# Two-layer cross-attention on one core: the first batch's set-up in another order

## The chip, the cores and the metric

The kernel runs on one core of a Trainium2 chip. The metric is the device time of one execution in microseconds; the runs shown are three, and their median counts. "TensorE" is the matmul engine (PE in the profile), "VectorE" DVE, "ScalarE" ACT, "GpSimd" POOL and "SyncE" SP; PEld stands for TensorE's weight loads.

## What is computed

Eight batches of 56 query rows of width 512 attend in two layers to the same context of 1500 rows of width 512, with 32 heads of 16 channels.

```
Q = (x @ Wq.T + bq);  K = (ctx @ Wk.T + bk);  V = (ctx @ Wv.T + bv)
attn = softmax(where(mask, Q K^T / sqrt(16), -inf));  y = attn V @ Wo.T + bo
x = layernorm(x + y) * g + b                       # layer 0
z = layernorm(x) * gamma + beta;  Q = z @ Wq1.T    # layer 1: K = V = ctx itself
out = x + softmax(mask(Q ctx^T / 4)) ctx @ Wout.T
```

All inputs and outputs are float32.

## The kernel before

The work is cut into 64 units: a layer, a quarter of the channels (128 of 512, 8 heads) and a batch. A list written out by hand (`START`, `first_units`, `turn_of`, `last_units`) says in which order TensorE does the parts of units and the jobs between them; the other engines walk the same list. The jobs are K(n, b), a key tile (128 channels by 500 positions), V(j, b), a value tile (125 positions by 512 channels), "R", a round of row maxima, and the queries, sums and output projections. `Banks` numbers the jobs in order and gives them two PSUM banks in turn, so a job waits until the job two places ahead of it has been read (`take_bank`).

Products of float32 precision are made from two parts: a rounded part (`_hi`, type fp32r) and the remainder (`_lo`), with three matmuls for one: hi·hi, hi·lo, lo·hi (lines 662 and 676). So the context (`xt_hi`, `xt_lo`), Wk (`wk_hi`, `wk_lo`) and Wv (`wv_hi`, `wv_lo`) each have to be split before the first tile. The context comes in four parts of 128 channels (k = 0 to 3), each split in four pieces of 375 columns (`PARTS` = 4): ScalarE casts (L912), VectorE subtracts (L1055).

The first batch's set-up before the change, engine by engine:

- SyncE (L403 to L428) issues all transfers: Wq0 and xT first, then Wv0 from memory to memory (`w_dram`), masks, eight small constants, context parts 0 and 1, then behind a wait for the copy the load of Wv0 into `wv_lo`, the copy of Wk0, context parts 2 and 3, the copy of the second batch's context (3 MB, L418), and behind another wait the load of Wk0 into `wk_lo` (L420). Later (L497 to L524) bias, masks, Wo0, x, the queries out to memory (L507) and, after a wait, those of batch 0 back (L509), then the split context out (L513 to L515) and the first loads of layer 1.
- TensorE (L849 to L862) makes the queries of all batches first, four tiles of plain float32 matmuls (L853), then waits for the fills and the split of Wv, then walks `START`: V0 to V5, K0 to K2, six pairs of a value tile and a round R, K3. Then comes `turn(0)` and unit 0.
- ScalarE (L902 to L919) evicts a query tile and casts a context part in turn, casts Wk as a whole (L914), then evicts the tiles of `START` in order (L890, L875).
- VectorE (L1025 to L1066) fills constants with memsets, makes the mask rows, splits Wv as a whole between parts 1 and 2 (L1049, L1051), subtracts the context pieces, splits the queries that came back from memory (L1020 to L1023), then the tiles of `START`.
- GpSimd (L1178 to L1185) makes `wk_lo` from Wk (L1181), spreads the first queries (L1175, L1176) and adds the bias to x.

```
START = [V(j, 0) for j in range(6)] + [K(0, 0), K(1, 0), K(2, 0)] + [x for j in range(6, J) for x in (V(j, 0), "R")] + [K(3, 0)]
raw_wq0 = a_flat[:, 0:KT * H].rearrange("p (k n) -> p k n", k=KT)
```

`a_flat` is the part of the tile `vals` that holds the values of layer 1 later; `e_raw` is the part that holds the raw context first and the value tiles afterwards. The profile therefore names Wq, x and the raw context all `vals`.

Of the kernel before, what the change touches and what calls it, by code (L numbers as in the profile page):

```python
# [78 lines left out]
START = [V(j, 0) for j in range(6)] + [K(0, 0), K(1, 0), K(2, 0)] + [x for j in range(6, J) for x in (V(j, 0), "R")] + [K(3, 0)]  # L79
# [69 lines left out]
class Banks:  # L149
# [3 lines left out]
    def __init__(self):  # L153
        jobs = [("Q", ct) for ct in range(KT)] + [x for x in START if x != "R"] + [("turn", 0)]
# [56 lines left out]
def cross_attention(nc, x, xT, ctx, ctxT, mask0, mask1, mask0T, mask1T,  # L211
# [4 lines left out]
    with stack:  # L216
# [71 lines left out]
        w_dram = nc.dram_tensor("weights", [2, H, H], F32, kind="Internal").ap()  # L288

        s_consts = sem("s_consts")  # L290
        s_q0w = sem("s_q0w")
        s_wcopy = sem("s_wcopy")
        s_wv = sem("s_wv")
# [25 lines left out]
        s_wv_split = sem("s_wv_split")  # L319
# [57 lines left out]
        raw_wq0 = a_flat[:, 0:KT * H].rearrange("p (k n) -> p k n", k=KT)  # L377
        xT_sb = wo[:, :, :].rearrange("p k n -> p (k n)")[:, 0:KT * B * S].rearrange("p (k n) -> p k n", k=KT)
# [23 lines left out]
        def _(sp):  # L402
            by_rows = lambda w: w.rearrange("(k p) n -> p k n", p=P)  # L403
            sp.dma_start(raw_wq0, by_rows(Wq0T)).then_inc(s_q0w, 16)
            sp.dma_start(xT_sb, by_rows(xT)).then_inc(s_q0w, 16)
            sp.dma_start(w_dram[0], Wv0T).then_inc(s_wcopy, 16)
# [50 lines left out]
            def load_q0(b):  # L457

                sp.wait_ge(s_blk, 2 * (AT[0, 3, b - 1] + 1))
                sp.dma_start(q_lo[0][:, :, :], q0_dram[:, :, b * S:(b + 1) * S]).then_inc(s_q0in, 16)  # L460
# [45 lines left out]
            sp.wait_ge(s_free_act, KT)  # L506
# [133 lines left out]
        def _(pe):  # L640
# [26 lines left out]
            def project_value(key):  # L667
# [5 lines left out]
                for k in range(KT):  # L673
                    if j == b == 0:
                        pe.wait_ge(s_split_lo, (k + 1) * PARTS)
# [135 lines left out]
            def behind(u, g, tokens, r):  # L811
                for x in tokens:
# [19 lines left out]
                    elif x[0] == "out":  # L832
                        output(x)
# [431 lines left out]
```

## Time and profile before

| | us |
|---|---|
| three runs | 1543.25, 1543.79, 1544.99 |
| median | 1543.79 |
| the profiled execution: its time | 1546.18 |
| the profiled execution: its span | 1544.4 |
| TensorE busy | 1486.3 |
| VectorE busy | 908.1 |
| GpSimd busy | 680.4 |
| ScalarE busy | 585.4 |

The span runs from the first to the last instruction of the profiled execution; the execution's own time is a little longer. The mean granted clock of TensorE over the span was 0.976 of full speed (2.4 GHz; the lower level is 1.2 GHz, shown as 0.50). Busy times of one engine are unions, so they can't exceed the span. In slices of 20 us TensorE is busy 11.26 and 11.30 us of the first two, and the whole of nearly all later ones.

### The profile page before, as it was taken

The numbers are of one execution on the slowest core, as the hardware profiler recorded it, in microseconds if no ns is written. First come the engines' busy times: TensorE is split into PE (matmuls) and PEld (weight loads), VectorE is DVE, ScalarE is ACT, GpSimd is POOL, SyncE is SP. The second block draws the span as 40 slices with busy tenths as digits, with TensorE's granted clock in tenths as the row PEclk, the third lists the DMA queues.
The fourth block names the chain that finished last, engine by engine and source line by source line (L and its number), as shares of the span: only waits on it lengthen the run. The fifth ranks groups of instructions, "written<-read, shape, count | busy, mean of one in ns | idle before, by whom it ended". The sixth has DMA issues, their size and how long they took to land.

```text
span 1544.4 us, 42586 instructions
## 1 busy us (share of the span) xinstructions
PE 1486.3 (96%) x18048; PEld 1148.9 (74%) x18048; DVE 908.1 (59%) x2292; ACT 585.4 (38%) x1194; POOL 680.4 (44%) x662
## 2 busy tenths in 40 slices
PE   5998999999999999999999999999999999999897
PEld 3776777877787777777777777777777877787775
DVE  4255535677356763568536783568636686366663
ACT  3233313443244433444334442344334443343233
POOL 0234223563346532465335552456325563356464
PEclk9999889999999999999999999999999999999798
DMA  9644431335413552145702556134711456012220
GB/s 338 235 149 164 170 113 70 115 127 196 169 62 115 193 210 101 61 145 181 268 27 90 172 196 222 52 115 141 240 54 61 145 166 228 1 62 83 93 79 25
DMA packets 117289, 209.66 MB, mean 136 GB/s; under 512 B 9724, under 2 KB 90492, under 8 KB 116508
## 3 DMA queue, kind: packets, MB, share of 16 engines
q1 hardware_dynamic: 116988, 206.60, 39.2%
q8 instruction: 143, 2.34, 0.7%
q14 instruction: 46, 0.38, 0.1%
q10 hardware_dynamic: 112, 0.34, 0.1%
HBM read 153.96 MB, written 76.57 MB: 149 GB/s over the span
## 4 chain that ended last, share of the span: by engine, by line
PE 90%; DVE 5%; DMA 3%; issue 1%; ACT 1%; POOL 0%; POOLq 0%; SPq 0%; ACTq 0%; DVEq 0%
PE sc_ps L741 23%; PE job_ps L664 18%; PE job_ps L677 18%; PE pv_ps L762 12%; PE max_ps L701 11%; PE job_ps L777 4%; PE job_ps L807 2%; PE job_ps L789 2%; DVE max_ps L979 2%; DVE xt_lo L966 1%; DMA wk_lo<-weights 1%; DMA weights<-in_Wk0T_dram 1%; DMA weights<-in_Wv0T_dram 1%; PE job_ps L707 0%; DVE norm L1087 0%
## 5 line engine op out<-in xcount | busy, mean ns | idle before, releaser
L979 DVE CUSTOM_DVE_ANT_0 max_ps<-max_ps,bias_row 112x500 f32<-112x500 f32 x768 | 506.9, 701 | 346.6 <-PE max_ps L701 345.8
L935 ACT ACTIVATE probs<-sc_ps 125x448 f32<-125x448 f32 x768 | 380.5, 542 | 414.5 <-PE sc_ps L741 378.1
L1199 POOL TENSOR_TENSOR acc<-acc,probs 125x448 f32<-125x448 f32 x384 | 442.7, 1178 | 124.1 <-ACT probs L935 124.1
L1199 POOL TENSOR_TENSOR acc<-probs 125x448 f32<-125x448 f32 x128 | 147.3, 1171 | 369.8 <-ACT probs L935 369.8
L741 PE MATMUL sc_ps<-max_rows,max_keys 64*125 64x224 f32 x1536 | 230.3, 272 | 2.0 <-DVE max_rows L991 1.5
L762 PE MATMUL pv_ps<-probs,vals 125*32 125x112 f32 x6144 | 230.1, 267 | 1.7 <-issue 1.1
L741 PEld LDWEIGHTS sc_ps<-max_rows,max_keys 64*125 64x125 f32 x1536 | 175.8, 188 | 6.4 <-issue 2.2
L677 PE MATMUL job_ps<-wv_hi,xt_hi 128*125 128x512 f32 x384 | 162.9, 424 | 8.7 <-ACT vals L890 5.5
L762 PEld LDWEIGHTS pv_ps<-probs,vals 125*32 125x32 f32 x6144 | 135.9, 110 | 46.7 <-issue 2.9
L664 PE MATMUL job_ps<-xt_hi,wk_hi 128*128 128x500 f32 x384 | 158.9, 414 | 4.2 <-DVE xt_lo L966 4.2
L875 ACT ACTIVATE key_hi<-job_ps,cols 128x500 fp32r<-128x500 f32 x96 | 65.1, 678 | 247.1 <-PE job_ps L664 189.8
L890 ACT ACTIVATE vals<-job_ps 125x512 f32<-125x512 f32 x96 | 57.1, 597 | 253.8 <-PE job_ps L677 253.8
L677 PE MATMUL job_ps<-wv_lo,xt_hi 128*125 128x512 f32 x384 | 153.2, 399 | 0.0
L677 PE MATMUL job_ps<-wv_hi,xt_lo 128*125 128x512 f32 x384 | 153.2, 399 | 0.0
L664 PE MATMUL job_ps<-xt_lo,wk_hi 128*128 128x500 f32 x384 | 150.1, 391 | 0.0
L664 PE MATMUL job_ps<-xt_hi,wk_lo 128*128 128x500 f32 x384 | 149.8, 390 | 0.0
L1175 POOL TENSOR_TENSOR blk_hi<-q_hi,hmask 128x224 fp32r<-128x224 f32 x64 | 37.5, 586 | 249.0 <-PE sc_ps L741 214.0
L741 PE MATMUL sc_ps<-blk_hi,key_hi 64*125 64x224 f32 x768 | 130.2, 294 | 1.7 <-issue 1.7
L741 PE MATMUL sc_ps<-blk_hi,key_lo 64*125 64x224 f32 x792 | 124.7, 273 | 0.0
L741 PE MATMUL sc_ps<-blk_lo,key_hi 64*125 64x224 f32 x768 | 120.0, 271 | 0.0
L741 PE MATMUL sc_ps<-blk_hi,mem_hi 64*125 64x224 f32 x672 | 112.0, 289 | 0.0
L979 DVE DVE_READ_ACCUMULATOR2_ANT chunk_max<- 112x1 f32 x768 | 108.4, 141 | 0.0
(92 smaller groups left out, 2372.3 us busy)
## 6 DMA issues: line engine op xcount, KB each, us to landing
vals<-in_ctx_dram SPq DMA_DIRECT2D x32, 750.0 KB
context_turned<-in_ctxT_dram SPq DMA_DIRECT2D x7, 3000.0 KB, 17.2
mem_hi<-context_hi SPq DMA_DIRECT2D x28, 750.0 KB, 6.7
xt_lo<-context_turned SPq DMA_DIRECT2D x21, 1000.0 KB, 5.2
context_hi<-xt_hi SPq DMA_DIRECT2D x21, 1000.0 KB, 4.2
context_lo<-xt_lo SPq DMA_DIRECT2D x21, 1000.0 KB, 7.7
mem_lo<-context_lo SPq DMA_DIRECT2D x27, 750.0 KB, 4.5
wo<-in_Wo0T_dram SPq DMA_DIRECT2D x8, 1024.0 KB, 8.1
```

The costliest lines, as they stand in the source:

```text
L664: mm = pe.matmul(bank[:, 0:CW], x, y, start=k == 0 and m == 0, stop=k == KT - 1 and m == 2)
L677: mm = pe.matmul(bank[0:TP, :], x, y, start=k == 0 and m == 0, stop=k == KT - 1 and m == 2)
L701: pe.matmul(max_ps[h][0:PW, 0:CW], q2, keys[rows_of(h), c * CW:(c + 1) * CW], start=True, stop=True).then_inc(s_max, 1)
L741: mm = pe.matmul(sc_ps[(n + h) % SC][0:TP, jj * WH:(jj + 1) * WH], x[rows_of(h), :], y[rows_of(h), :], start=m == 0 and (jj == 0 or len(pa ...
L762: mm = pe.matmul(pv_ps[CG * p:CG * p + CG, 0:PW], vals[0:TP, v0, :], tile_of(n + h)[:, jj, q * PW:(q + 1) * PW], start=j == 0, stop=j == J ...
L777: mm = pe.matmul(bank[CG * p:CG * p + CG, 0:PW], vals[0:TP, ONES, :], x[h][:, jj, q * PW:(q + 1) * PW], start=n == 0 and jj == 0, stop=n = ...
L875: nc.scalar.activation(key_hi[:, ct % 2, c * CW:(c + 1) * CW], job_ps[banks.slot(key)][:, 0:CW], ACT.Identity, bias=cols[:, 1, ct:ct + 1]) ...
L890: nc.scalar.activation(e_flat[0:TP, j * H:(j + 1) * H], job_ps[banks.slot(key)][0:TP, :], ACT.Copy).then_inc(s_free_act, 1)
L935: nc.scalar.activation(tile_of(n).rearrange("p j c -> p (j c)"), sc_ps[n % SC][0:TP, 0:W], ACT.Exp).then_inc(s_exp, 1)
L979: nc.vector.tensor_tensor_reduce(out=bank, in0=bank, in1=bias_row[:, layer, c * CW:(c + 1) * CW], scale=1.0, scalar=FLOOR, op0=ALU.add, op ...
L1175: nc.gpsimd.tensor_tensor(blk_hi[:, par(u), :, :], q_hi[layer][:, ct, :].bitcast(F32).unsqueeze(1).to_broadcast(shape), m, ALU.mult).then_ ...
L1199: nc.gpsimd.tensor_tensor(acc[0:TP, h, :], first, probs[0:TP, n % RING * W:(n % RING + 1) * W], ALU.add).then_inc(s_acc, 1)
```

## The change

The set-up of the first batch is put in another order, and three buffers change their place:

- Wv0 and Wk0 are loaded straight from the inputs, Wv0 by parts beside the context's parts into `wo`, Wk0 into the place that held Wq0 (`raw_wk`). `w_dram` and the two copies through it are gone.
- ScalarE casts Wv by parts in front of the context pieces of the same part, GpSimd subtracts `wv_lo` by parts, and VectorE takes over the subtraction of `wk_lo`.
- The queries are no longer the first of TensorE's jobs: they come behind V0 to V4 and are members of `START`. Wq0 is loaded into `wo` once `wv_lo` is done, xT into `a_flat` once `wk_lo` is done.
- VectorE's fills, mask rows and constants come behind the splits; `s_fill` is awaited by TensorE behind `START` instead of ahead of it.
- The first batch's queries are taken from `q0_all` directly; the trip through memory remains for the other batches.
- The copy of the second context is issued behind the queries' way out to memory (`copy_ctx(1)`).

```diff
-START = [V(j, 0) for j in range(6)] + [K(0, 0), K(1, 0), K(2, 0)] + [x for j in range(6, J) for x in (V(j, 0), "R")] + [K(3, 0)]
+START = [V(j, 0) for j in range(5)] + [("Q", ct) for ct in range(KT)] + [V(5, 0), K(0, 0), K(1, 0), K(2, 0)] + [x for j in range(6, J) for x in (V(j, 0), "R")] + [K(3, 0)]
...
-        raw_wq0 = a_flat[:, 0:KT * H].rearrange("p (k n) -> p k n", k=KT)
-        xT_sb = wo[:, :, :].rearrange("p k n -> p (k n)")[:, 0:KT * B * S].rearrange("p (k n) -> p k n", k=KT)
+        raw_wk = a_flat[:, 0:KT * H].rearrange("p (k n) -> p k n", k=KT)
+        xT_sb = a_flat[:, 0:KT * B * S].rearrange("p (k n) -> p k n", k=KT)
...
-            sp.dma_start(raw_wq0, by_rows(Wq0T)).then_inc(s_q0w, 16)
-            sp.dma_start(xT_sb, by_rows(xT)).then_inc(s_q0w, 16)
-            sp.dma_start(w_dram[0], Wv0T).then_inc(s_wcopy, 16)
+            for k in range(KT):
+                sp.dma_start(e_raw[:, k, :], ctxT[0, k * P:(k + 1) * P, :]).then_inc(s_first[k], 16)
+                sp.dma_start(wo[:, k, :], Wv0T[k * P:(k + 1) * P, :]).then_inc(s_first[k], 16)
+            sp.dma_start(raw_wk, by_rows(Wk0T)).then_inc(s_wk, 16)
...
-            for k in range(KT):
-                sp.dma_start(e_raw[:, k, :], ctxT[0, k * P:(k + 1) * P, :]).then_inc(s_first[k], 16)
-                if k == 1:
-                    sp.wait_ge(s_wcopy, 16)
-                    sp.dma_start(wv_lo[:, :, :].bitcast(F32), by_rows(w_dram[0])).then_inc(s_wv, 16)
-                    sp.dma_start(w_dram[1], Wk0T).then_inc(s_wcopy, 16)
-            sp.dma_start(ctx_dram[1], ctxT[1]).then_inc(s_ctx, 16)
-            sp.wait_ge(s_wcopy, 32)
-            sp.dma_start(wk_lo[:, :, :].bitcast(F32), by_rows(w_dram[1])).then_inc(s_wk, 16)
+            sp.wait_ge(s_wv_lo, KT)
+            sp.dma_start(wo[:, :, :], by_rows(Wq0T)).then_inc(s_wq, 16)
+            sp.wait_ge(s_wk_lo, 1)
+            sp.dma_start(xT_sb, by_rows(xT)).then_inc(s_xT, 16)
...
-            sp.wait_ge(s_free_act, KT)
+            sp.wait_ge(s_free_act, banks.freed(("Q", KT - 1)))
             sp.dma_start(q0_dram, q0_all).then_inc(s_q0out, 16)
-            sp.wait_ge(s_q0out, 16)
-            sp.dma_start(q_lo[0][:, :, :], q0_dram[:, :, 0:S]).then_inc(s_q0in, 16)
+            copy_ctx(1)
...
+            def queries0(key):
+                _, ct = key
+                if ct == 0:
+                    pe.wait_ge(s_wq, 16)
+                    pe.wait_ge(s_xT, 16)
+                bank = take_bank(key)
+                for k in range(KT):
+                    mm = pe.matmul(bank[:, 0:B * S], wo[:, k, ct * P:(ct + 1) * P], xT_sb[:, k, :], start=k == 0, stop=k == KT - 1)
+                mm.then_inc(s_job, 1)
...
+            behind(-1, 0, START, 0)
             pe.wait_ge(s_fill, FILLS)
-            pe.wait_ge(s_wv_split, 2)
-            behind(-1, 0, START, 0)
...
             for k in range(KT):
-                act.wait_ge(s_first[k], 16)
+                act.wait_ge(s_first[k], 32)
+                nc.scalar.activation(wv_hi[:, k, :], wo[:, k, :], ACT.Copy).then_inc(s_wv_hi, 1)
                 for n in range(PARTS):
                     t = slice(n * PT, (n + 1) * PT)
                     nc.scalar.activation(xt_hi[:, k, t], e_raw[:, k, t], ACT.Copy).then_inc(s_split_hi, 1)
             act.wait_ge(s_wk, 16)
-            nc.scalar.activation(wk_hi[:, :, :], wk_lo[:, :, :].bitcast(F32), ACT.Copy).then_inc(s_wk_hi, 1)
+            nc.scalar.activation(wk_hi[:, :, :], raw_wk, ACT.Copy).then_inc(s_wk_hi, 1)
...
+            for k in range(KT):
+                for n in range(PARTS):
+                    t = slice(n * PT, (n + 1) * PT)
+                    dve.wait_ge(s_split_hi, k * PARTS + n + 1)
+                    nc.vector.tensor_tensor(xt_lo[:, k, t], e_raw[:, k, t], xt_hi[:, k, t].bitcast(F32), ALU.subtract).then_inc(s_split_lo, 1)
+            dve.wait_ge(s_wk_hi, 1)
+            nc.vector.tensor_tensor(wk_lo[:, :, :], raw_wk, wk_hi[:, :, :].bitcast(F32), ALU.subtract).then_inc(s_wk_lo, 1)
...
+            for k in range(KT):
+                pool.wait_ge(s_wv_hi, k + 1)
+                nc.gpsimd.tensor_tensor(wv_lo[:, k, :], wo[:, k, :], wv_hi[:, k, :].bitcast(F32), ALU.subtract).then_inc(s_wv_lo, 1)
             pool.wait_ge(s_consts, CONSTS)
             pool.wait_ge(s_fill, FILLS)
-            pool.wait_ge(s_wk_hi, 1)
-            nc.gpsimd.tensor_tensor(wk_lo[:, :, :], wk_lo[:, :, :].bitcast(F32), wk_hi[:, :, :].bitcast(F32), ALU.subtract).then_inc(s_wk_lo, 1)
             spread_queries(0)
```

## Rows read from the trace of the kernel before

**Rows 1.** The page: the span, TensorE's busy time, and the chain that ended last by engine.
```profile
span 1544.4 us, 42586 instructions
...
PE 1486.3 (96%) x18048; PEld 1148.9 (74%) x18048; DVE 908.1 (59%) x2292; ACT 585.4 (38%) x1194; POOL 680.4 (44%) x662
...
PE 90%; DVE 5%; DMA 3%; issue 1%; ACT 1%; POOL 0%; POOLq 0%; SPq 0%; ACTq 0%; DVEq 0%
```

**Rows 2.** The chain of waits from the start: start us, us, what.
```profile
0.73 0.47 SPq L404
...
1.78 9.60 DMA weights<-in_Wv0T_dram
...
11.83 9.92 DMA weights<-in_Wk0T_dram
...
21.77 14.81 DMA wk_lo<-weights
...
36.60 1.91 ACT wk_hi L914
38.51 0.49 ACT vals L890
...
39.05 12.90 PE job_ps L677 x48
```

**Rows 3.** TensorE in order of time: the queries, V2's first matmul, V5's first matmul.
```profile
8.74 13.69 PE L853 MATMUL job_ps<-wo,vals 128*128 128x448 f32 x32 [8.74 <-DMA wo<-in_xT_dram]
...
39.05 0.79 PE L677 MATMUL job_ps<-wv_hi,xt_hi 128*125 128x512 f32 x1 [5.52 <-ACT vals L890]
...
49.00 0.39 PE L677 MATMUL job_ps<-wv_hi,xt_hi 128*125 128x512 f32 x1
```

**Rows 4.** TensorE by stretches (V2, V3, V4): from:to and length, busy us, clock, DMA.
```profile
39.05:43.42 4.37, 4.37 (x12) 3.44 (x13) 0.63 0.52 125
43.42:46.22 2.80, 2.80 (x14) 2.23 (x12) 1.00 1.13 385
46.22:49.00 2.78, 2.78 (x13) 2.22 (x12) 1.00 0.92 283
```

**Rows 5.** Transfers issued in the first 110 us: count, KB, us to landing.
```profile
vals<-in_Wq0T_dram SPq DMA_DIRECT2D x1, 1024.0 KB, 5.6
```

**Rows 6.** The four context parts of L413: time from issue to landing.
```profile
DMA to landing us min/median/max: 7.3/9.5/12.2
```

**Rows 7.** Context parts 2 and 3 moving alone: ScalarE busy, clock, DMA share, GB/s.
```profile
20.00:23.50 3.50, 0.10 (x1) 1.00 0.93 381
```

**Rows 8.** ScalarE until 39 us, the groups: busy us, mean ns, idle before.
```profile
L912 ACT ACTIVATE xt_hi<-vals 128x375 fp32r<-128x375 f32 x16 | 6.9, 506 | 3.4 <-DMA vals<-in_ctxT_dram 3.4
...
L906 ACT ACT_TABLE_LOAD x1 | 1.3, 1283 | 13.5 <-PE job_ps L853 13.5
```

**Rows 9.** VectorE, then GpSimd, in order of time during the set-up.
```profile
9.55 0.06 DVE L1036 MEMSET pair_of<- 32x1 f32 x1
...
21.13 2.29 DVE L1051 TENSOR_TENSOR wv_lo<-wv_lo,wv_hi 128x2048 fp32r<-128x2048 f32 x1
24.09 1.93 DVE L1055 TENSOR_TENSOR xt_lo<-vals,xt_hi 128x375 fp32r<-128x375 f32 x4 [0.67 <-ACT xt_hi L912]
...
38.68 4.56 POOL L1181 TENSOR_TENSOR wk_lo<-wk_lo,wk_hi 128x2048 fp32r<-128x2048 f32 x1 [38.24 <-ACT wk_hi L914]
```

**Rows 10.** VectorE's subtractions alone and beside GpSimd; GpSimd's additions beside them and alone.
```profile
145.66 1.26 DVE L966 TENSOR_TENSOR xt_lo<-xt_lo,xt_hi 128x500 fp32r<-128x500 f32 x2
...
161.89 2.35 DVE L966 TENSOR_TENSOR xt_lo<-xt_lo,xt_hi 128x500 fp32r<-128x500 f32 x2 [1.12 <-ACT xt_hi L882]
...
160.99 2.71 POOL L1199 TENSOR_TENSOR acc<-probs 125x448 f32<-125x448 f32 x2 [9.68 <-ACT probs L935]
...
178.64 2.25 POOL L1199 TENSOR_TENSOR acc<-acc,probs 125x448 f32<-125x448 f32 x2 [2.28 <-ACT probs L935]
```

**Rows 11.** SyncE's issues in order of time, the last of the first set and the next.
```profile
97.59 0.43 SPq L439 DMA_DIRECT2D mem_hi<-context_hi  x1
123.21 0.58 SPq L460 DMA_DIRECT2D q_lo<-queries  x1
```

More of the change, by code:

```diff
@@ L153, in __init__ @@
     def __init__(self):
-        jobs = [("Q", ct) for ct in range(KT)] + [x for x in START if x != "R"] + [("turn", 0)]
+        jobs = [x for x in START if x != "R"] + [("turn", 0)]
         for u, groups in enumerate(AFTER):
@@ L287, in cross_attention @@
         x1_dram = nc.dram_tensor("between_layers", [B, S, H], F32, kind="Internal").ap()
-        w_dram = nc.dram_tensor("weights", [2, H, H], F32, kind="Internal").ap()
         s_consts = sem("s_consts")
-        s_q0w = sem("s_q0w")
-        s_wcopy = sem("s_wcopy")
-        s_wv = sem("s_wv")
+        s_wq = sem("s_wq")
+        s_xT = sem("s_xT")
         s_wk = sem("s_wk")
@@ L847, in unit @@
                     turn(u + 1)
-            pe.wait_ge(s_q0w, 32)
-            for ct in range(KT):
-                bank = take_bank(("Q", ct))
-                for k in range(KT):
-                    mm = pe.matmul(bank[:, 0:B * S], raw_wq0[:, k, ct * P:(ct + 1) * P], xT_sb[:, k, :], start=k == 0, stop=k == KT - 1)
-                mm.then_inc(s_job, 1)
+            behind(-1, 0, START, 0)
             pe.wait_ge(s_fill, FILLS)
-            pe.wait_ge(s_wv_split, 2)
-            behind(-1, 0, START, 0)
             turn(0)
@@ L919, in _ @@
                     key_hi_part(x)
+                elif x[0] == "Q":
+                    act.wait_ge(s_job, banks.done(x))
+                    nc.scalar.activation(q0_all[:, x[1], :], job_ps[banks.slot(x)][:, 0:B * S], ACT.Identity,
+                                         bias=cols[:, 0, x[1]:x[1] + 1], scale=SCALE).then_inc(s_free_act, 1)
             pieces = 0
@@ L1036, in _ @@
                 nc.vector.memset(pair_of[quarter, p % PR:p % PR + 1], 1.0).then_inc(s_fill, 1)
-            dve.wait_ge(s_maskin, 32)
-            for layer in range(2):
-                nc.vector.tensor_scalar(bias_bf[:, layer, :], mask_rows[layer], 0.0, MASKED, ALU.is_equal, ALU.mult).then_inc(s_mask, 1)
-                nc.vector.tensor_scalar(bias_f[:, layer, :], mask_rows[layer], 0.0, MASKED, ALU.is_equal, ALU.mult).then_inc(s_mask, 1)
-            dve.wait_ge(s_consts, CONSTS)
-            nc.vector.tensor_copy(ident_r[:, :], ident_sb).then_inc(s_fill, 1)
-            nc.vector.tensor_tensor(hmask[:, 0:HG], hmask[:, 0:HG], hmask[:, HG:HU], ALU.add).then_inc(s_fill, 1)
-            nc.vector.tensor_scalar(cols[:, 0, :], bq_raw[:, :], SCALE, None, ALU.mult).then_inc(s_bq, 1)
-            for k in range(KT):
-                if k == 2:
-                    dve.wait_ge(s_wv, 16)
-                    nc.vector.tensor_copy(wv_hi[:, :, :], wv_lo[:, :, :].bitcast(F32)).then_inc(s_wv_split, 1)
-                    dve.wait_ge(s_wv_split, 1)
-                    nc.vector.tensor_tensor(wv_lo[:, :, :], wv_lo[:, :, :].bitcast(F32), wv_hi[:, :, :].bitcast(F32), ALU.subtract).then_inc(s_wv_split, 1)
-                for n in range(PARTS):
-                    t = slice(n * PT, (n + 1) * PT)
-                    dve.wait_ge(s_split_hi, k * PARTS + n + 1)
-                    nc.vector.tensor_tensor(xt_lo[:, k, t], e_raw[:, k, t], xt_hi[:, k, t].bitcast(F32), ALU.subtract).then_inc(s_split_lo, 1)
-            queries0(0)
             r = 0
@@ L1064, in _ @@
                     key_lo_part(x)
+                elif x == ("Q", KT - 1):
+                    queries0(0)
             set_rows(0)
```

34 lines of the change are left out of this document (25 added, 9 removed).

## The prediction

> **What bounds the kernel now.** I read the page first. TensorE is busy in 96% of the span and the chain that ended last is 90% TensorE [rows 1], so the time is a sum of TensorE work plus the places where that engine waits. A change of the first batch's set-up can only move the moment from which TensorE runs through. The second view is therefore the start of the chain of waits. There it is not TensorE that stands, but three transfers in a row: Wv0 is copied from memory to memory (9.60 us), then Wk0 (9.92 us), then Wk0 is read into `wk_lo` (14.81 us). After them come one ScalarE cast of Wk (1.91 us) and one eviction of a value tile, and only at 39.05 us does TensorE start the third value tile; from there on it runs through [rows 2]. So the first 39 us hold four query tiles and two value tiles, and a hole of 5.52 us in front of the third.
>
> The mark for the comparison is the start of V(5, 0). Everything behind it (V5, the keys K0 to K2, the pairs of V and R, K3, unit 0) has the same order in both kernels, and its start now is 49.00 us: V2 starts at 39.05, V2 takes 4.37 us, V3 and V4 take 2.80 and 2.78 [rows 3, 4]. The question is when V5 starts afterwards.
>
> **The change part by part.**
>
> *Arrival of the data.* Before, Wq is issued at 0.73 us and its 1.05 MB land 5.6 us later, at 6.3 [rows 2, 5]. Now the first two issues are context part 0 (0.77 MB) and Wv part 0 (0.26 MB), 1.03 MB together, so I take 6.3 us as well. The other end is the shortest landing of a context part behind others, 7.3 us [rows 6], which gives 8.0 us. The next parts follow at the rate of the stretch in which two context parts moved alone, 381 GB/s [rows 7]: 1.03 MB in 2.7 us, so parts 1 to 3 land at 9.0, 11.7 and 14.4 us, and Wk (1.05 MB) at 17.1. The two memory-to-memory copies are gone, and the 3 MB copy of the second context no longer stands ahead of Wk; each of these is on the old chain.
>
> *ScalarE.* Its first instruction now needs part 0 and begins with the table load of 1.28 us, which waited for its first input before, too [rows 8]: 7.6 us. For each part it then casts Wv (512 columns) and four context pieces. The context takes 1.72 us a part (6.9 us for 16). The Wv cast lies between 0.51 us for 375 columns and 1.91 us for 2048 [rows 2, 8]: by a straight line 0.62 us, in a row about 0.55. That is 2.27 us a part, so ScalarE ends part 3 at 16.7 us. Wk has landed at 17.1, its cast ends at 19.0 and V0 is evicted at 19.6.
>
> *VectorE and GpSimd.* VectorE subtracts four context pieces a part, 1.93 us, 7.7 us in all [rows 9]. GpSimd now makes `wv_lo`, a quarter of the 2048 columns that took it 4.56 us: 1.14 us a part, 4.6 us in all [rows 9]. If both ran freely, VectorE would end 0.55 us behind ScalarE, at 17.2 us. The trace says that they don't. Two VectorE subtractions of this kind (500 columns, both inputs in SBUF) take 1.26 us with GpSimd idle; beside two GpSimd additions they take 2.35 us, and these additions 2.71 us where two others take 2.25 us [rows 10]. In the joint case the work runs from 160.99 to 164.24 us, 3.25 us, against 1.26 + 2.25 = 3.5 us one after the other: next to nothing is gained by running them together. The two engines therefore count as one here. Its work is 7.7 + 4.6 = 12.3 us, it starts when the first Wv cast is done (7.6 + 0.6 = 8.2 us), and it has a backlog from then on, because 3.07 us a part is more than the 2.27 of ScalarE and the 2.7 of the transfers. The last piece of `xt_lo` is ready at 20.5 us. This is the step of the sum that counts most; its ends are 17.2 and 20.5, and I take 20.5, since the nearest rows are almost fully serial.
>
> The Trainium skill (SBUF — State Buffer, Who interferes with whom) says of this pair of engines that a VectorE instruction with two SBUF inputs and a GpSimd instruction that reads SBUF hold a shared port in turn, "for the whole instruction", and it speaks against the placement of the Wv subtraction. By that rule too the end is 20.5; without it the sum would be 17.2 and 3.3 us more would be gained.
>
> *TensorE.* V0's first nine matmuls lie in the gaps while the parts arrive. From 20.5 us it has V0's last three (a quarter of a tile, 0.7 us), and V1 to V4: four tiles at 2.80 us, 11.2 us. The first tile after the hole took 4.37 instead of 2.80 us with the granted clock at 0.63 on average, partly at 1.2 GHz [rows 4]; I take the same extra of 1.6 us once, because TensorE is again mostly idle ahead of 20.5. V4 ends at 34.0 us. V2 needs the bank of V0, evicted at 19.6, so that is free long before.
>
> *Queries.* The 32 query instructions took 13.69 us from 8.74 us [rows 3], behind an idle engine. Less the same 1.6 us that is 12.1; at the other end it stays 13.7. I take 12.1, as TensorE comes to them at speed. They end at 46.1 us, and this is the new start of V5. Their inputs: Wq goes into `wo` once the last `wv_lo` is done (by my order of the shared pair about 16.2 us), and lands some 6 us later. xT waits for `wk_lo`. This subtraction is now on VectorE, 2.29 us as for Wv before [rows 9], from 20.5 to 22.8. xT is issued then, and by the 5.6 us of Wq lands at 28.4; by the 12.2 us of the slowest context part [rows 6] at 35.0. The first leaves 5.6 us in hand, the second is 1 us late.
>
> *What is moved and hidden.* VectorE's fills now come behind `wk_lo`. They were done 9.61 us after the start of the span [rows 9], so they end by about 34 us, and the first reader (GpSimd's spread, behind the queries) comes at 47. The mask rows are ready at about 24 us, and bias and mask go out behind xT; the first maximum needs them behind V6, at about 60. In SP's queue that is: Wq, xT, then bo, bias, masks, as before in front of Wo, x and the queries' way out. The round trip of the first queries through memory goes, but it hid behind V and K tiles: worth nothing. The second context's copy moves behind the queries, to some 47 us, ahead of the 6 MB that keep the split context. Before, SP had issued its last transfer of this batch at 98.01 us and then waited until 123.21 us to load the next queries [rows 11]: 25 us in hand. The copy is 3.07 MB, 8 us at 381 GB/s, and the next unit comes 3 us sooner: 14 us remain. If that cover went, each us beyond it would be one of TensorE in unit 2.
>
> **Sum.** 8.2 + 12.3 = 20.5; + 0.7 + 11.2 + 1.6 = 34.0; + 12.1 = 46.1. V5 started at 49.00, so 2.9 us are gained. The profiled execution took 1546.18 us around a span of 1544.4, so it would be 1543.3 around 1541.5. The median shown is 2.39 us below the profiled time; from it the forecast is 1543.8 - 2.9 = 1540.9 us. Read the other way: V2 starts at 25.6 instead of 39.05 us, 13.4 sooner, and doesn't pay the slow clock itself, 1.6; the four query tiles, once hidden under the transfers, now stand on the path and take back 12.1.
>
> **Rivals.**
> *The two engines run freely.* Then the last piece is ready at 17.2 us, the gain is 6.2 us and the time 1537.6. For it: the pieces are short (375 columns) and GpSimd works only 1.14 us a part. Against it: the joint case of [rows 10]. Chance 0.14.
> *TensorE reaches full speed during V0.* Its nine early matmuls come in three groups; if the clock is already 2.4 GHz at 20.5 us, the 1.6 us go: gain 4.5, time 1539.3. Against: it had stood before the slow tile as well. Chance 0.14.
> *Given back later.* TensorE gains 2.9 us at V5, but the copy and the kept context run together with unit 0, or VectorE's waits in unit 2 grow by as much: gain near 0, 1543.8. For it: the margin shrinks from 25 to 14 us. Chance 0.09.
> *The queries' input comes too late (slower).* xT now waits for the last link of the split chain. Place: TensorE in front of Q0. TensorE is there at 34.0; each us of a later landing costs one, and a hole brings back 1.6 us of slow clock. It gets slower than before when xT lands later than 34.0 + 2.9 - 1.6 = 35.3 us, 12.5 us after its issue; Wk took 14.81 behind the big copy [rows 2], which would be 37.6 us: 3.6 + 1.6 - 2.9 = 2.3 us lost, 1546.1. Against: no big copy is in the queue at that time. Chance 0.07.
> *The forecast* has 0.56.
>
> **How the numbers follow.** This kernel's measurement tells about 0.2% (3.1 us) from no change, and the forecast of 2.9 lies on that edge. Within the forecast's own range of 1.2 to 4.2 us (part 0 landing at 8.0 costs 1.7; a partly free pair gives 1.3) I put two fifths above 3.1. Faster: 0.14 + 0.14 + 0.22 = 0.50. Slower by over 3.1: most of the late xT and a little of the part given back, 0.05. Same: 0.45. The range: low end near the free pair, 1537.5; high end near no gain, 1543.6.
>
> **What would show it.** In the changed profile: the first `xt_hi` at about 8.2 us; the last `xt_lo` at 20.5 (17.2 with free engines), with VectorE's pieces at up to 1.2 us beside GpSimd; TensorE without a hole from there; Q0 at 34.0 with no wait for a DMA; V5 at 46.1; turn(0) and the end of the span earlier by the same 2.9. A wait of Q0 for xT, a first eviction later than V1, or a longer wait in unit 2 would prove it wrong.

## The result and the profile after

The changed kernel takes 1534.93 us (median of five runs, 1532.64 to 1537.23), the kernel before 1543.79 (1543.25 to 1544.99); the ratio is 0.9942, with a 95% interval of 0.9927 to 0.9956. That is 8.9 us less, where 2.9 were forecast, and below the low end of the range (1537.5). The profiled execution took 1532.64 us around a span of 1530.8, against 1546.18 around 1544.4: these two differ by 13.5 us, more than the medians do, so a part of what the pair of traces shows is chance. Which part is the first question below.

The page of the kernel after, the lines that answer to [rows 1]:

```profile
span 1530.8 us, 42596 instructions
...
PE 1479.8 (97%) x18048; PEld 1143.9 (75%) x18048; DVE 909.0 (59%) x2291; ACT 588.0 (38%) x1198; POOL 682.3 (45%) x665
...
PE 92%; DVE 5%; issue 1%; ACT 0%; DMA 0%; POOL 0%; POOLq 0%; SPq 0%; ACTq 0%; DVEq 0%
```

TensorE's busy time fell by 6.5 us with the same 18048 matmuls, beside a granted clock of 0.982 instead of 0.976: less slow clock, not less work. The other 7.1 us of the span's 13.6 are idle time of TensorE. Next the start of the chain of waits of the kernel after, which answers to [rows 2]:

```profile
2.14 7.12 DMA wo<-in_Wv0T_dram
...
9.28 0.63 ACT wv_hi L905
9.91 0.41 ACT xt_hi L908
...
10.35 8.54 DVE xt_lo L1036 x12
18.89 0.14 issue
19.03 13.71 PE job_ps L674 x51
32.73 12.03 PE job_ps L684 x32
44.77 2.79 PE job_ps L674 x12
47.55 8.16 PE job_ps L660 x36
```

The three transfers in a row have become one. What stands behind it is VectorE's subtraction of twelve context pieces, and then TensorE without a hole: the rest of V0 and V1 to V4 (51 matmuls), the queries (32), V5 (12), K0 to K2 (36). V5 stands at 44.77 us in the chain and ends at 47.55, where it ended at 51.95 before [rows 2]: 4.4 us sooner. (In the order of time, where neighbouring matmuls overlap, its first matmul starts at 44.25 us; 49.00 is that kind of mark.) The three engines ahead of TensorE, in order of time, ScalarE first, with the idle time in front in brackets:

```profile
0.74 1.28 ACT L905 ACT_TABLE_LOAD   x1 [0.74 <-PEq L1264]
5.51 0.63 ACT L905 ACTIVATE wv_hi<-wo 128x512 fp32r<-128x512 f32 x1 [3.49 <-DMA wo<-in_Wv0T_dram]
6.05 1.72 ACT L908 ACTIVATE xt_hi<-vals 128x375 fp32r<-128x375 f32 x4
9.28 0.63 ACT L905 ACTIVATE wv_hi<-wo 128x512 fp32r<-128x512 f32 x1 [1.52 <-DMA wo<-in_Wv0T_dram]
```

GpSimd in the same kernel:

```profile
6.22 1.27 POOL L1184 TENSOR_TENSOR wv_lo<-wo,wv_hi 128x512 fp32r<-128x512 f32 x1 [5.78 <-ACT wv_hi L905]
9.99 1.28 POOL L1184 TENSOR_TENSOR wv_lo<-wo,wv_hi 128x512 fp32r<-128x512 f32 x1 [2.50 <-ACT wv_hi L905]
```

And VectorE:

```profile
6.58 2.69 DVE L1036 TENSOR_TENSOR xt_lo<-vals,xt_hi 128x375 fp32r<-128x375 f32 x4 [6.58 <-ACT xt_hi L908]
10.35 8.53 DVE L1036 TENSOR_TENSOR xt_lo<-vals,xt_hi 128x375 fp32r<-128x375 f32 x12 [1.08 <-ACT xt_hi L908]
```

The table load, which took until 14.8 us in the kernel before [rows 8], now runs at 0.74 us and is over long before the first data. The shared pair starts at 6.22 us. Its first part ends at 9.27, after 3.05 us; it stands for 0.7 us, because part 1 is cast only from 9.28 on; the other three parts take from 9.99 to 18.88, 2.97 us each.

### The profile page after: what moved, and what is told of

Read it like the earlier page. It is cut to its first block, busy times and chain, and to the rows that moved or that the text cites. A ratio compares the mean times of both kernels' runs of the same rounds, so it can differ in the third digit from the quotient of the medians.

```text
span 1530.8 us, 42596 instructions
## 1 busy us (share of the span) xinstructions
PE 1479.8 (97%) x18048; PEld 1143.9 (75%) x18048; DVE 909.0 (59%) x2291; ACT 588.0 (38%) x1198; POOL 682.3 (45%) x665
## 4 chain that ended last, share of the span: by engine, by line
PE 92%; DVE 5%; issue 1%; ACT 0%; DMA 0%; POOL 0%; POOLq 0%; SPq 0%; ACTq 0%; DVEq 0%
PE sc_ps L748 23%; PE job_ps L660 18%; PE job_ps L674 18%; PE pv_ps L769 12%; PE max_ps L708 11%; PE job_ps L784 4%; PE job_ps L814 2%; PE job_ps L796 2%; DVE max_ps L982 2%; DVE xt_lo L969 1%; PE job_ps L684 1%; DVE xt_lo L1036 1%; DMA wo<-in_Wv0T_dram 0%; PE job_ps L714 0%; POOL acc L1204 0%
## 5 line engine op out<-in xcount | busy, mean ns | idle before, releaser
L769 PEld LDWEIGHTS pv_ps<-probs,vals 125*32 125x32 f32 x6144 | 135.7, 110 | 46.1 <-issue 2.3
```

Source lines behind the costliest of these rows:

```text
L769: mm = pe.matmul(pv_ps[CG * p:CG * p + CG, 0:PW], vals[0:TP, v0, :], tile_of(n + h)[:, jj, q * PW:(q + 1) * PW], start=j == 0, stop=j == J ...
```

## The experiments

To see where a kernel wins or loses, each trace was laid beside the first trace of the kernel before, at one instruction that every unit has (VectorE's maximum over a unit's columns; at 81.69 us for unit 0). The table has the lead in us at that point, worked out from the start times. "Ratio" is against the kernel before, measured at the same time, with its 95% interval; where two medians come from different rows, the ratios are the fairer comparison.

| kernel | unit 0 | unit 4 | unit 5 | unit 63 | median us | ratio |
|---|---|---|---|---|---|---|
| after, first trace | 4.37 | 2.84 | 8.99 | 15.11 | 1534.93 | 0.9942 [0.9927, 0.9956] |
| e12 after, again | 4.40 | 2.82 | 5.72 | 11.00 | 1533.53 | 0.9927 [0.9915, 0.9940] |
| e5 before, again | -1.54 | -2.92 | -2.92 | 2.44 | 1544.11 | 0.9998 [0.9988, 1.0008] |
| e6 before, all later | -6.18 | -6.24 | -6.26 | -0.87 | 1549.28 | 1.0025 [1.0016, 1.0034] |
| e1 after, all later | 0.74 | -1.06 | 1.85 | 4.89 | 1533.31 | 0.9933 [0.9916, 0.9950] |
| e2 after, copy early | 3.67 | 1.95 | 4.86 | 10.17 | 1537.70 | 0.9949 [0.9937, 0.9961] |
| e3 after, Wv on VectorE | 6.48 | 4.95 | 11.14 | 16.70 | 1531.32 | 0.9909 [0.9894, 0.9924] |
| e7 before, normalise held | -0.80 | -0.85 | 4.61 | 10.99 | 1538.71 | 0.9962 [0.9950, 0.9975] |
| e13 after, held | 4.32 | 2.81 | 8.26 | 12.09 | 1534.62 | 0.9928 [0.9914, 0.9942] |
| e9 before, copy late | 8.99 | 6.00 | 6.00 | 11.33 | 1535.38 | 0.9930 [0.9917, 0.9944] |
| e10 before, wk_lo on VectorE | -0.52 | -0.56 | -0.59 | 4.75 | 1544.62 | 1.0001 [0.9992, 1.0010] |
| e11 after, table late | 4.41 | 3.10 | 4.55 | 8.21 | 1539.55 | 0.9969 [0.9957, 0.9981] |
| e14 e11 and held | 4.33 | 4.63 | 6.87 | 12.42 | 1535.84 | 0.9935 [0.9922, 0.9948] |
| e4 queries first | 11.91 | 11.66 | 19.28 | 23.45 | 1524.96 | 0.9869 [0.9857, 0.9882] |
| e15 e4 again | 10.77 | 8.87 | 16.47 | 22.26 | 1524.92 | 0.9864 [0.9851, 0.9878] |
| e8 e4 and held | 11.96 | 9.04 | 14.51 | 18.67 | 1527.28 | 0.9884 [0.9865, 0.9903] |

The lead of the first pair grows at four places: 4.4 us up to unit 0; 6.15 between units 4 and 5; 4.4 us in all at units 19, 20 and 25; 1.6 from there to unit 63. Unit 3 takes 1.5 back, and so does the end behind unit 63 (the span gains 13.6). The places behind unit 5 are no work of the change. The kernel before, run again (e5), has them too (at units 19, 20 and 25 together every other trace gains 4.0 to 4.5 us): its lead over its own first trace goes from -2.92 at unit 5 to +2.44 at unit 63, and in the first trace the cause of the largest can be read, in the chain of waits of the kernel before:

```profile
524.08 1.66 issue
...
529.92 3.23 PE job_ps L677 x12
533.15 0.41 PE max_ps L701 x2
533.56 0.91 PE sc_ps L741 x16
...
534.57 6.07 DMA max_keys<-mask_rows
```

TensorE stood 1.66 us for nothing that the profile shows, then had a slow tile (3.23 us) and a wait for the keys of the mask in this trace; e5 has none of the three there. So the first trace of before lost about 5 us behind unit 5 by chance, and the comparison goes on with e5 and e12.

**The pair again (e5, e12).** Both kernels once more, without an edit.

> The kernel before, unchanged, for a second trace of it. The trace that the prediction read was of an execution of 1546.18 us, above the median of 1543.8 to 1544.4. Theory A (where the stalls fall): V5 starts at 49.0 us again, and units 0 to 4 and the even stretches repeat to 0.1 us, but the spells at units 5, 19, 25 and 63 come out otherwise, so the span differs by some us from 1544.4 with a sum that the spells explain. If the later part is fixed by the program, all units repeat within 0.3 us.

> The changed kernel, unchanged, for a second trace and more executions beside these. Theory A (the later stalls fall at chance): V5 again at 44.4 +- 0.3 us, the normalise 2.5 us, but the sum behind differs from the first trace (1530.8) by up to 5 us, and the executions spread over 1532 to 1540.

From e5 to e12 the lead is 5.9 us at unit 0 and still 5.7 at unit 4, 8.6 at unit 5 and 8.6 at unit 63, and the spans differ by 8.7 (1543.6 and 1534.9), the medians of the first comparison by 8.9. So two places carry the gain: the set-up, and something between units 4 and 5. Why 5.9 at the set-up and not 4.4 is in e5's chain of waits:

```profile
21.48 15.59 DMA wk_lo<-weights
...
37.08 1.91 ACT wk_hi L914
38.99 0.49 ACT vals L890
...
39.53 13.95 PE job_ps L677 x48
```

Against [rows 2], Wk landed 0.5 us later and the four tiles V2 to V5 took 13.95 instead of 12.90. The start of V5 at 49.00 [rows 3], the mark of the forecast, is the earliest of four traces in which this part of the program is the same: the others have 49.52 (e10), 49.79 (e7) and 50.53 us (e5).

**All of it later (e1, e6).** Is the end simply the start moved? Two small transfers, each waited for, were put ahead of everything, in the kernel after (e1) and before (e6).

```diff
+            for n in range(2):
+                sp.dma_start(hsel[:, :], halves).then_inc(s_delay, 16)
+                sp.wait_ge(s_delay, 16 * (n + 1))
```

> The changed kernel with one edit: SyncE first loads the small halves constant twice, each time waiting for the landing, so the whole set-up starts some 4.5 us later (about 2.2 us for each round trip) and nothing else moves. Theory A (where the stalls fall): the set-up itself gave 4.4 us, and the rest of the 8.9 us comes from later stalls (slow-clock spells, the first normalise beside GpSimd, waits for instructions) whose size depends on when they fall. Then the total does not rise by exactly the delay: start of V5 at about 49 us, but the total anywhere from 1537 to 1545, with spells in other places than in the changed kernel's trace. Theory B (the moved context copy made the later stages faster): the later stages keep their gain, so the total is the changed kernel's 1534.9 plus the delay, 1539.4 +- 1, and the distances between the units stay as in the changed kernel's trace.

> The kernel before with the same delay of 3.6 us ahead of its first load as in the delayed version of the changed kernel. Theory A (where the stalls fall): the set-up is 3.6 us later at V5 (52.6), but the total does not rise by as much as that, since the changed kernel with the delay did not rise at all (1533.3 against 1534.9); the same 1540 to 1548 us. Rival (a delay adds what it is, and the changed kernel's missing rise was luck between two sittings): 1544.4 + 3.6 = 1548 us.

In the kernel before, the delay costs 4.64 us at unit 0 against e5, 3.3 at unit 63, and 0.0027 of the ratio, 4.2 us: it reaches the end. In the kernel after it costs 3.6 us at unit 0, but the median stayed (1533.31 against 1534.93 and 1533.53), with runs from 1532.29 to 1541.64. The profiled one is the longest (1541.64) and its trace carries the loss to the end (4.89 at unit 63 against 11.00 in e12), which the other five don't show. A full delay would be 0.9935 + 0.0023 = 0.9958, just outside the interval. What can be seen is the clock: those five runs have a mean granted clock of 0.984 to 0.987, the eleven runs of the kernel after and e12 have 0.979 to 0.984, and the longest run of e1 has 0.976. So the delayed kernel mostly ran at a better clock; why is open. In the kernel before, the delay (the first query starts 3.6 us later, at 12.23 instead of 8.67) arrives at the end in full.

**The second context's copy (e2, e9).** e2 is the kernel after with the copy back in the set-up, ahead of the load of Wq; e9 is the kernel before with the late copy and the first queries taken directly (which lets the copy follow), and nothing else of the change.

```diff
+            sp.dma_start(ctx_dram[1], ctxT[1]).then_inc(s_ctx, 16)
...
-            copy_ctx(1)
```

```diff
-            sp.dma_start(ctx_dram[1], ctxT[1]).then_inc(s_ctx, 16)
...
-            sp.wait_ge(s_q0out, 16)
-            sp.dma_start(q_lo[0][:, :, :], q0_dram[:, :, 0:S]).then_inc(s_q0in, 16)
+            copy_ctx(1)
```

> The changed kernel with the second context's copy issued before the load of Wq instead of behind the queries. Theory B (the moved copy made the later stages faster): the later gain goes, 1539.4 us with the set-up gain of 4.4 us kept, or more where xT is late: the copy of 3 MB stands ahead of Wq and xT, so xT lands 8 us later (35 instead of 27) and Q0 waits about 2 us with a slow clock behind it, V5 at about 48 us. Theory A (where the stalls fall): the total is set by V5's start plus a few us of chance, 1535 to 1544.

> The kernel before with two parts of the change alone: the second context's copy behind the queries' way out, and the first queries split directly (without the trip through memory, which would come late behind the copy). Weights still go through memory, queries first. The copy of 3 MB no longer stands ahead of Wk, which was issued at 21.8 us and landed 14.8 us later; by the 5.6 us of Wq it lands at 27.5. Theory (the large copy in front of Wk was most of the hole): no hole in front of V2, V5 at about 42 us instead of 49.0, earlier than the whole change's 44.4. Rival (the two memory-to-memory copies of the weights were the delay): Wk lands at 33 us or later and V5 stays behind 45. As to the first normalise: if one of these two parts makes it short, it takes 2.5 us here; else 4.6.

e2 loses 0.7 us at unit 0 and about 0.0014 of the ratio against the mean of after's two (2 us, on the edge of what these runs can tell). Behind unit 0 its lead grows by 6.5 us, that of e12 by 6.6, so the later place of the copy is not what wins the time behind unit 0. e9 is the surprise of the study: this one part alone gives 0.0068 against e5, 10.5 us, and 10.5 us of lead at unit 0, where the whole change gives 5.9. The chain of waits of e9:

```profile
28.01 14.95 PE job_ps L677 x63
42.96 8.15 PE job_ps L664 x36
```

The hole before V2 is gone: V0 to V5 run through from 28.01 us, and the keys start at 42.96, where the kernel after starts them at 47.55. In e9's list of issues Wk lands 7.0 us after its issue instead of 14.81:

```profile
wv_lo<-weights SPq DMA_DIRECT2D x1, 1024.0 KB, 7.7
wk_lo<-weights SPq DMA_DIRECT2D x1, 1024.0 KB, 7.0
```

Both memory-to-memory trips of the weights remain (9.5 and 9.9 us). What cost the kernel before its hole was the 3 MB copy queued ahead of Wk, and while that hole and the transfers existed the queries were free. (The direct taking of the first queries was not tried apart from the copy; nothing of it is on this chain.) The change removes the hole, but lets the queries (12.03 us) onto the path. In the whole time e9 and the kernel after are level, 0.9930 against 0.9942 and 0.9927: e9 keeps a long VectorE instruction that the kernel after has in a short form, which comes below, under the normalise.

**Queries first (e4, e15).** So e4 takes the direct loads and the late copy of the change and makes the queries first again, under the arrival of the parts; Wv then goes through a small buffer of two parts, Wk takes Wq's place behind the queries. Its edit is shown against the kernel after and shortened.

```diff
-START = [V(j, 0) for j in range(5)] + [("Q", ct) for ct in range(KT)] + [V(5, 0), K(0, 0), K(1, 0), K(2, 0)] + ...
+START = [V(j, 0) for j in range(6)] + [K(0, 0), K(1, 0), K(2, 0)] + ...
...
+            sp.dma_start(raw_wq0, by_rows(Wq0T)).then_inc(s_q0w, 16)
+            sp.dma_start(xT_sb, by_rows(xT)).then_inc(s_q0w, 16)
...
+            for k in range(2, KT):
+                sp.wait_ge(s_wv_lo, k - 1)
+                load_wv(k)
+            sp.wait_ge(s_job, banks.done(("Q", KT - 1)))
+            sp.dma_start(raw_wq0, by_rows(Wk0T)).then_inc(s_wk, 16)
```

> Another set-up: the queries first as in the kernel before, direct loads as in the changed one. Wq, xT and the constants are loaded first, then context parts and Wv by parts (two slots of 512 columns beside Wq), Wk into Wq's place behind the queries; VectorE makes both remainders; the first queries are split directly and the second context's copy comes late. The queries' 13.7 us then lie beside the transfers. Expected: Q from 8.7 to 22.4 us, the last xt_lo at 24 us, V5 at about 36 us against 44.4 in the changed kernel and 49.0 before, so the total is 8 us below the changed kernel's, 1527 us, give or take 3 us of later spells. If the order of the set-up does not matter because something in the first units waits for the transfers (masks, the first bias row, x), V5 is early and the time is lost by unit 1.

> The queries-first set-up, unchanged, once more beside these: 1525 +- 2 us, some 9 us below the changed kernel, with V5 at 37 us and the normalise at 2.5 us.

1524.96 and, run again, 1524.92 us: 1.3% below the kernel before, and some 9 to 10 us below the kernel after (1534.93, 1533.53). It beats both, and e3 (1531.32) as well, and is the version to keep. The chain of waits of e4:

```profile
15.12 5.76 DMA vals<-in_Wv0T_dram
...
25.08 14.95 PE job_ps L683 x63
40.03 8.14 PE job_ps L669 x36
```

The keys start at 40.03 us, 7.5 sooner than in the kernel after; the last link before TensorE is now the fourth part of Wv.

**The Wv subtraction on VectorE (e3).** This tests the step on which the sum hung, the shared pair.

```diff
+                dve.wait_ge(s_wv_hi, k + 1)
+                nc.vector.tensor_tensor(wv_lo[:, k, :], wo[:, k, :], wv_hi[:, k, :].bitcast(F32), ALU.subtract).then_inc(s_wv_lo, 1)
...
-            for k in range(KT):
-                pool.wait_ge(s_wv_hi, k + 1)
-                nc.gpsimd.tensor_tensor(wv_lo[:, k, :], wo[:, k, :], wv_hi[:, k, :].bitcast(F32), ALU.subtract).then_inc(s_wv_lo, 1)
```

> The changed kernel with the four subtractions that make wv_lo on VectorE, in front of the context pieces of the same part, and GpSimd idle meanwhile. Shared pair (VectorE and GpSimd run one after the other, 12.3 us of work together): VectorE alone has 7.7 + 4 x 0.57 = 10.0 us and is paced by the landings, so the last xt_lo is ready at 17.3 us instead of 18.9 and V5 starts at 42.9 instead of 44.4. Free engines: VectorE gets 2.3 us more work than before, so the last xt_lo comes no earlier than 18.9 us. Total: V5's gain of 1.5 us plus or minus the later spells.

VectorE in e3, the first part:

```profile
6.26 0.69 DVE L1034 TENSOR_TENSOR wv_lo<-wo,wv_hi 128x512 fp32r<-128x512 f32 x1 [6.26 <-ACT wv_hi L905]
6.87 1.92 DVE L1038 TENSOR_TENSOR xt_lo<-vals,xt_hi 128x375 fp32r<-128x375 f32 x4
```

Four pieces take 1.92 us again, as alone [rows 9], and not 2.69. One engine that does both needs 2.5 us a part, less than two that share (3.05); the last piece is ready at 16.9 us instead of 18.9, the lead at unit 0 grows by 2.1, and the ratio falls from 0.9942 and 0.9927 to 0.9909. The forecast's mechanism stands; engines that run freely would have left the last piece no earlier than 18.9 us.

**The normalise of unit 4 (e7, e8, e13).** Between units 4 and 5 the first layer's output of batch 0 is normalised, and the first queries of layer 1 wait for it. VectorE's instruction for that, in order of time, in the kernel before:

```profile
210.18 4.63 DVE L1087 TENSOR_SCALAR norm<-resid,mv,rstd 56x512 f32<-56x512 f32 x1 [0.66 <-POOL rstd L1210]
```

What GpSimd does beside it:

```profile
210.12 2.23 POOL L1199 TENSOR_TENSOR acc<-probs 125x448 f32<-125x448 f32 x2
212.32 2.21 POOL L1199 TENSOR_TENSOR acc<-acc,probs 125x448 f32<-125x448 f32 x2
```

And what follows on the chain:

```profile
210.18 4.64 DVE norm L1087
...
217.11 7.01 PE job_ps L807 x32
224.11 4.04 PE job_ps L677 x12
```

In the kernel after the same instruction, and what GpSimd does beside it:

```profile
207.33 2.46 DVE L1091 TENSOR_SCALAR norm<-resid,mv,rstd 56x512 f32<-56x512 f32 x1 [0.66 <-POOL rstd L1215]
...
207.27 2.24 POOL L1204 TENSOR_TENSOR acc<-probs 125x448 f32<-125x448 f32 x2
209.47 2.41 POOL L1204 TENSOR_TENSOR acc<-acc,probs 125x448 f32<-125x448 f32 x2
```

and its chain:

```profile
212.61 3.71 PE job_ps L814 x32
216.31 2.86 PE job_ps L674 x12
```

In both kernels four GpSimd additions stand in a row and the normalise starts 0.06 us behind the first of them. It lasts about as long as all four (4.41 us) in the one kernel, about as long as two (2.24) in the other. In the other batches there is no such difference: from the second to the seventh it takes 2.47 or 2.48 us in both. TensorE waits 3.2 us for it before and 1.8 us (for an eviction) after. Its clock falls soon after the wait in the one case (0.59 from 215 to 227.5 us) and stays at 1.00 in the other: 32 query matmuls take 7.01 us instead of 3.71, and the value tile 4.04 instead of 2.86. That makes 3.3 + 1.2 us of clock, 1.4 of waiting and 0.3 of slower matmuls between the wait and the queries, 6.2 us. Nothing in the edit is near this place. To measure it by itself, GpSimd was made to wait for the normalise, once a batch:

```diff
+                    if LN[2] in AFTER[u][g]:
+                        pool.wait_ge(s_norm, b + 1)
```

> The kernel before with one edit: GpSimd waits for the second normalise of a batch before it goes on with its additions, so the normalise runs without GpSimd beside it. In the trace of before the first one took 4.63 us beside four additions (210.18 to 214.81), TensorE stood 3.2 us and then ran at half clock until 227 us. Theory (the shared pair makes this stall): the normalise takes under 1 us in all eight batches, TensorE goes on about 4 us sooner in unit 4 and keeps its speed, and the total falls by 4 to 9 us, 1535 to 1540. Rival (GpSimd's additions, now later, hold ScalarE's next tile instead): the stall stays at 3 us with another releaser, and the total is 1544 +- 2.

> The queries-first set-up with the same wait of GpSimd for the normalise. If both gains are real and independent: the queries-first version's 1525.0 less what remains of the stall in unit 4 there (the normalise took 2.5 us and TensorE waited 3 us; 2 to 4 us with the slow clock behind it), 1521 to 1523 us. If the wait only moves the stall, 1525 +- 2.

> The changed kernel with GpSimd waiting for the normalise before its next additions. The normalise then takes 0.54 us in most batches. In the queries-first version this gave nothing (1527.3 against 1525.0), in the kernel before 6 us. If the changed kernel owes its low time to the normalise falling well, nothing is left to gain here: 1534 +- 2.

VectorE's row in e7:

```profile
211.04 0.54 DVE L1087 TENSOR_SCALAR norm<-resid,mv,rstd 56x512 f32<-56x512 f32 x1 [0.66 <-POOL rstd L1210]
```

Alone it takes 0.54 us. The kernel before falls from 1544.11 to 1538.71 us (ratio 0.9998 to 0.9962). In the trace 5.5 us are gained between units 4 and 5: TensorE's wait is 0.7 us shorter (2.48, now for an eviction), and the rest is clock, with the query matmuls at 3.71 us. Its ten runs fall into two groups, 1536.05 to 1537.47 at a mean clock of 0.981 and 1539.95 to 1542.41 at 0.976 to 0.980, and the median lies between them: the hold doesn't give the full gain in every run. The kernel after doesn't gain from the same line (0.9928 against 0.9927 and 0.9942), nor does e4 (0.9884 against 0.9869 and 0.9864). There the short normalise no longer ends TensorE's wait, an eviction does, and with the hold that wait grows from 1.80 to 2.48 us. With the hold in both, after is ahead of before by 0.0034, 5.2 us, and by 5.1 at unit 0: this is the set-up's share, measured without the long normalise.

The clock behind this wait follows the length of the normalise in part only. The 32 query matmuls took 7.01 us in all six traces with the long one (before, e5, e6, e9, e10, e11). Of the eleven with a short or a held one they took 3.71 us in seven (after, e3, e4, e7, e8, e13, e15) and 7.01 in four (e1, e2, e12, e14).

**What turns the normalise (e10, e11, e14).** e10 moves the kernel before's `wk_lo` to VectorE, as the change does; e11 gives the kernel after one more wait on ScalarE, which puts the table load behind the first landing, as the forecast had it; e14 is e11 with the hold.

```diff
+            dve.wait_ge(s_wk_hi, 1)
+            nc.vector.tensor_tensor(wk_lo[:, :, :], wk_lo[:, :, :].bitcast(F32), wk_hi[:, :, :].bitcast(F32), ALU.subtract).then_inc(s_wk_lo, 1)
```

```diff
+                if k == 0:
+                    act.wait_ge(s_first[k], 32)
```

> The kernel before with the subtraction of wk_lo on VectorE instead of GpSimd, one part of the change alone. V5 stays at 49.0 us, since K0 comes behind it. If GpSimd's list of instructions decides how long the first normalise waits beside the additions, it takes 2.5 us here, TensorE's first wait for it falls from 3.2 us to about 1, and the total is 2 to 6 us below 1544.9; if not, 4.6 us and the same total within 1 us.

> The changed kernel with one more wait for the first part ahead of ScalarE's first cast, so the table load comes behind the wait, as the forecast had it. Expected: the first cast starts 1.28 us after the landing instead of with it (about 6.8 instead of 5.5 us) and the start of V5 moves. If the first part is on the path, V5 is 1.3 us later (45.7); if VectorE's start behind the second part sets the end (its last twelve pieces start at 10.35 us behind the landing of Wv part 1), the delay is absorbed and V5 stays at 44.4 +- 0.2.

> The changed kernel with the table load behind the wait (1539.6 us alone) and GpSimd waiting for the normalise. Theory (the normalise's place among the additions is the whole of these 5 us): the same time as the changed kernel held, within 1.5 us, so about 1534. Rival (the added wait costs 5 us somewhere else): 1539 again.

e10 measures 1.0001 and its normalise is 4.63 us: GpSimd's work in the set-up doesn't turn it. e11 has the load where it was put, in its chain of waits:

```profile
5.52 1.28 ACT L907
6.81 0.63 ACT wv_hi L907
...
7.88 11.46 DVE xt_lo L1038 x16
...
32.72 12.03 PE job_ps L684 x32
44.74 2.79 PE job_ps L674 x12
```

V5 still stands at 44.74 us. The pair doesn't stand between part 0 and part 1 any more (11.46 us for 16 pieces) and ends at 19.3 us instead of 18.9; TensorE makes up the rest, with V4 done 13.4 us behind the pair instead of 13.8. So the load cost nothing. And yet e11 is about 5 us slower than the kernel after (1539.55), and the first thing to be found for it is one row of VectorE:

```profile
204.09 4.63 DVE L1093 TENSOR_SCALAR norm<-resid,mv,rstd 56x512 f32<-56x512 f32 x1 [0.66 <-POOL rstd L1217]
```

With the hold in both the difference is gone but for 0.0007, less than the intervals tell: 0.9935 (e14) against 0.9928 (e13). So a wait 200 us earlier, which moved nothing at V5, turned the normalise from the short form to the long, and holding GpSimd takes nearly all of the 5 us back. The traces themselves account for less: between units 4 and 5 e11 gains 1.5 us where e12 gains 2.9, and at unit 63 it is 2.8 us behind e12. The normalise was long in before, e5, e6, e9, e10 and e11, short in after, e1, e2, e3, e4, e12 and e15. The same program had the same form in both of its traces, each time (before and e5, after and e12, e4 and e15), so by these three pairs it goes with the program and not with the run. It isn't the distance to the additions either, 0.06 us in both forms. None of the parts tried alone turns it in the kernel before; what decides it stays open.

## Why the prediction was wrong

**The mechanism of the set-up was right.** VectorE and GpSimd count as one engine: 3.05 and 2.97 us a part against 3.07 predicted, and e3 removed the effect. The queries took 12.03 us (12.1), the stretch from the last `xt_lo` to Q0 13.8 (13.5, the slow clock of the first matmuls in it), and xT was there in time (5.0 us to landing, 5.6 forecast). The copy behind the queries took 18.0 us where the text had 8, but it held nobody up: the lead is 4.37 us at unit 0 and 4.38 at unit 2.

**Arrival, the first term: 1.6 us too late.** The text had part 0 landing at 6.3 us, the table load behind it and the first cast done at 8.2; the last `xt_lo` at 20.5. Part 0 was there at 5.5, the load was over by then, the pair started at 6.2, stood 0.7 us for part 1, worked 11.9 us instead of 12.3 and was done at 18.9. The prediction read [rows 8] as a load that waits for its first input; in the kernel before it stood behind separate waits, in the kernel after it ran ahead. e11 shows that this error is worth nothing at V5: with the load behind the landing the pair is done at 19.3 and V5 stands at 44.74. In this part the landing was taken too late, and "has a backlog from then on" is false by 0.7 us when the start is early. V5 came at 44.77 and not at 46.1: 1.3 us.

**The base, V5 at 49.00: 0.5 to 1.5 us too early.** This was one execution. The second trace of the same kernel has V5 1.5 us later, e7 and e10 have it 0.8 and 0.5 us later. Set-up gain: 5.9 us at unit 0 from e5 to e12, 5.2 by the ratios of e7 and e13; 2.9 forecast. These two errors alone would have left the time at about 1543.8 - 5.9 = 1537.9 to 1543.8 - 5.2 = 1538.6 us, inside the forecast's range.

**"Everything behind V5 has the same order", so the same length: the step that failed, and the one that took the time out of the range.** The order is the same, the lengths aren't. The prediction put the difference behind V5 at nothing. The normalise of unit 4 was 4.63 us in one kernel and 2.46 in the other, and with the clock behind it that was worth 2.9 (e5 to e12) to 6.15 us (first pair) on the traces, and 5.4 as the medians of e5 and e7 have it. The prediction read the same contention in the set-up [rows 10] and didn't look for it elsewhere on the path. The trace of before had the row to find it: a VectorE instruction of 4.63 us whose like takes 2.47 in the next six batches. That the change would turn it into the short form couldn't be read from that trace, and the runs don't show why it does. The rival "given back later" looked behind V5 too, but at other waits and with the wrong sign.

**The sum, once more.** 5.2 to 5.9 us of set-up and some 3 to 5 of normalise and clock make 8 to 11; 8.9 and 11.3 (e12, by its ratio) were measured. A loss of 1.5 us at unit 3, in which the first twelve key matmuls run in 3.77 us (after), 4.03 (e12) and 3.53 (e5) instead of 2.91, stands in e5 as well as in e12 and so takes no part in this.

The Trainium skill (SBUF — State Buffer, Who interferes with whom) has the engine that issues first hold the shared port pair "for the whole instruction" while the other is blocked. The 3.05 us a part agree with that, and so does a normalise that is blocked by the addition that began 0.06 us ahead of it. That addition alone takes 1.14 us; the normalise took 2.46 or 4.63 us, so here the measurement goes beyond the one instruction that held the pair.

## What to carry to other kernels

Ask first which queued transfer makes the hole: one large memory-to-memory copy moved behind the critical loads gave 10.5 us, more than the re-ordered set-up (5 to 6 us), which paid for its gain with work that had been hidden. A VectorE instruction on the path that starts beside a row of GpSimd additions can cost several us, and an edit far away can change how much. Look for rows whose duration is a multiple of their like, and try holding GpSimd for that one instruction: it gave 5.4 us where the row was long and nothing where it was short. Before a few us are given to an edit, run both kernels twice and lay the traces side by side unit by unit.

## What the hardware showed unasked

- A VectorE instruction of 0.54 us took 2.46 or 4.63 us beside GpSimd's additions, the length of two or of four of them: by these durations it loses its turn more than once, not only to the instruction that was running. Both forms have the same four additions at the same distance.
- The same hole of TensorE need not give the same clock. In the kernel after, the queries behind it ran in 3.71 us, in its repetition e12 in 7.01, at the same place and with the same 2.46 us normalise. The stretch from 207 to 227 us in e12, TensorE's busy time, clock, DMA share and GB/s:

```profile
207.00:227.00 20.00, 18.20 (x114) 0.74 0.44 164
```

and in the kernel after:

```profile
207.00:227.00 20.00, 18.20 (x148) 1.00 0.58 216
```

Both are busy for 18.20 us, but at 0.74 of the clock TensorE gets through 114 instructions in it, at 1.00 through 148.
- ScalarE's table load runs ahead of the wait of the first cast in the kernel after (0.74 us), but behind a separate wait in front of it (5.52 us in e11, 13.52 before), and takes 1.28 us either way.
- From unit 0 to unit 3 the traces lose nothing (before, e6, e7, e10), 1.5 us (after, e1 to e5, e11 to e14) or 3.0 (e8, e9, e15), whatever was edited; in the kernel after it is a group of slower matmuls, at the start of unit 3.
